# Two convolution mixers: residual added by identity products in the accumulation banks, bias and skip products cut into parts among the heads

### Which function is being tuned?

```python
# layer 0: H = 16 heads of width 8, kv = outer product of context slices
kv = jnp.einsum('bhil,bhjl->bijhl', k_, v_)
y = irfft(rfft(kv, n=2 * L) * rfft(ssm_kernel, n=2 * L))[..., :L]
out = y + kv * D[None, None, None, :, None]
out = jnp.einsum('bijhl,bhil->bjhl', out, q_)
...
# layer 1: the same form, the product of x and context, with a skip term by bias
kv = vr[:, :, :, None, :] * x2r[:, :, None, :, :]
y = irfft(rfft(kv, n=2 * L) * rfft(k, n=2 * L))[..., :L]
skip = bias.astype(jnp.float32).reshape(H, num_heads)[None, :, :, None, None]
y = y + kv * skip
out = jnp.einsum('bhijl,bhil->bhjl', y, x1r)
...
# behind each part
m = jnp.mean(x, axis=axis, keepdims=True)
v = jnp.var(x, axis=axis, keepdims=True)
return (x - m) / jnp.sqrt(v + eps)
```

### Which lines change?

The turn-back is no longer a transpose that overwrites the banks: banks 4 to 7 are opened with `xN` by a product with the identity (`begin_with_x`, two ahead of the heads and two behind them), and `oT` is added to them by products with the identity (`turn_back`). The norm behind (`norm_summed`, and `norm_and_turn` with `summed`) reads the sum from the banks. In layer 1 the products with bias are cut into four parts each and placed among the heads, the reduction of `bx1v` stands behind head 7, and GpSimd adds the skip term for heads 0 to 13, VectorE that for heads 14 and 15.

```diff
--- before.py
+++ after.py
@@ -547,7 +547,8 @@
             with sp.Fori(1, CH // 4) as i:
                 for slot in range(4):
                     load_toep(toep1, 1, 4 * i + slot, slot)
-            sp.wait_ge(sum_done, 1)
+            sp.wait_ge(skip_add, 2)
+            sp.wait_ge(sum_done, 2)
             sp.dma_start(wd1[:], w_ffn1[:, :, F_WD:F_WD + D].rearrange("f p d -> p f d")).then_inc(wd_in, 16)
             for f in range(2, FB):
                 load_ffn1(f, f % 2)
@@ -733,20 +734,41 @@
             pool.wait_ge(bx1_done, 1)
             conv_products(1, 0, 0, xTv, cT)
             conv_products(1, 1, 1, xTv, cT)
+            def scaled_products(m, j):
+                batches = slice(j * B // 2, (j + 1) * B // 2)
+                return pool.tensor_tensor(bx1v[:, m, batches, :], bx1[:, m, batches, :], xTv[:, m, batches, :], ALU.mult)
+
+            def skip_products(m, j):
+                sk = skr[:, m, j * CH * B // 2:(j + 1) * CH * B // 2].unsqueeze(2).broadcast_to([P, CH * B // 2, CI])
+                batches = slice(j * B // 2, (j + 1) * B // 2)
+                return pool.tensor_tensor(bx1[:, m, batches, :].rearrange("p b (h j) -> p (b h) j", j=CI),
+                                          cT[:, m, batches, :].rearrange("p b (h j) -> p (b h) j", j=CI), sk, ALU.mult)
+
+            scaled_products(0, 0)
+            for h in range(2, 8):
+                conv_products(1, h, h % 2, xTv, cT)
+                if h % 2 == 1:
+                    ins = scaled_products(h // 2 % 2, h // 4)
+            ins.then_inc(bx1v_done, 1)
+            for h in range(8, 11):
+                conv_products(1, h, h % 2, xTv, cT)
+            pool.wait_ge(skr_done, 1)
+            skip_products(0, 0)
+            conv_products(1, 11, 1, xTv, cT)
+            skip_products(1, 0)
+            conv_products(1, 12, 0, xTv, cT)
+            conv_products(1, 13, 1, xTv, cT)
+            skip_products(0, 1)
+            conv_products(1, 14, 0, xTv, cT)
+            skip_products(1, 1).then_inc(skip_add, 1)
+            conv_products(1, 15, 1, xTv, cT)
+            pool.wait_ge(skip_add, 1)
+            pool.wait_ge(osum_done, 4 * CH - 4)
             for m in range(DK):
-                ins = pool.tensor_tensor(bx1v[:, m, :, :], bx1[:, m, :, :], xTv[:, m, :, :], ALU.mult)
-            ins.then_inc(bx1v_done, 1)
-            with pool.Fori(1, CH // 2) as i:
-                conv_products(1, 2 * i, 0, xTv, cT)
-                conv_products(1, 2 * i + 1, 1, xTv, cT)
-
-            pool.wait_ge(skr_done, 1)
-            for m in range(DK):
-                sk = skr[:, m, :].unsqueeze(2).broadcast_to([P, B * CH, CI])
-                ins = pool.tensor_tensor(bx1[:, m, :, :].rearrange("p b (h j) -> p (b h) j", j=CI),
-                                         cT[:, m, :, :].rearrange("p b (h j) -> p (b h) j", j=CI), sk, ALU.mult)
+                ins = pool.tensor_tensor(oT[:, m, :, 0:CI * (CH - 2)], oT[:, m, :, 0:CI * (CH - 2)],
+                                         bx1[:, m, :, 0:CI * (CH - 2)], ALU.add)
             ins.then_inc(skip_add, 1)
-            pool.wait_ge(sum_done, 1)
+            pool.wait_ge(sum_done, 2)
             for f in range(2):
                 split_ffn1(f, f)
 
@@ -851,7 +873,7 @@
                 act.activation(diag[:, h, :], ident, ACT.Identity, scale=dskip[:, h:h + 1]).then_inc(diag_done, 1)
             two_at_a_time(act, NH, head)
 
-            def norm_and_turn(layer_norm, turn=True, high=False, lead=0, first_bank=0):
+            def norm_and_turn(layer_norm, turn=True, high=False, lead=0, first_bank=0, summed=False):
 
                 def deviations(j):
                     half = slice(j * B // 2, (j + 1) * B // 2)
@@ -862,7 +884,8 @@
                 act.wait_ge(ln_scale, layer_norm + 1)
                 for i in range(B // 2):
                     b = lead * B // 2 + i
-                    act.activation(xN[:, b, :], rN[:, b, :], ACT.Identity, bias=shift[:, i:i + 1],
+                    x = bank[:, 4 + b // 2, (b % 2) * D:(b % 2 + 1) * D] if summed else rN[:, b, :]
+                    act.activation(xN[:, b, :], x, ACT.Identity, bias=shift[:, i:i + 1],
                                    scale=rstd[:, b:b + 1]).then_inc(ln_x0, 1)
                 deviations(1 - lead)
                 if not turn:
@@ -884,7 +907,7 @@
             norm_and_turn(0, first_bank=4)
             for h in range(4, CH):
                 skip_diagonal(h)
-            norm_and_turn(1, high=True)
+            norm_and_turn(1, high=True, summed=True)
 
 
             def silu(i):
@@ -976,7 +999,7 @@
             for n, (k, j) in enumerate(((0, 0), (1, 0), (0, 1), (1, 1))):
                 act.wait_ge(xt_psum, 12 + n + 1)
                 act.activation(xT[:, k, j * HALF:(j + 1) * HALF], bank[:, 2 * k + j, :], ACT.Copy).then_inc(xt_act, 1)
-            norm_and_turn(4, high=True)
+            norm_and_turn(4, high=True, summed=True)
 
             def high_input(n):
                 c, w = n // 2, n % 2
@@ -1125,6 +1148,30 @@
             evac_k(0, 0, 1)
             two_at_a_time(dve, NH, head)
 
+            def summed(b):
+                return bank[:, 4 + b // 2, (b % 2) * D:(b % 2 + 1) * D]
+
+            def norm_summed(layer_norm, produced, steps):
+
+                dve.wait_ge(ln_x0, 4 * layer_norm)
+                for j in range(2):
+                    half = slice(4 * j, 4 * j + 4)
+                    dve.wait_ge(produced, steps[2 * j + 1])
+                    for b in range(4 * j, 4 * j + 4):
+                        ins = dve.bn_stats(st[:, b, :], summed(b))
+                    link(ins)
+                    for b in range(4 * j, 4 * j + 4):
+                        ins = dve.bn_aggr(mv[:, b, :], st[:, b, :])
+                    ins.then_inc(ln_var, 1)
+                    dve.wait_ge(ln_sd, 2 * layer_norm + j + 1)
+                    link(dve.reciprocal(rstd[:, half], sd[:, half]))
+                    if j == 0:
+                        dve.scalar_tensor_tensor(shift[:], mv[:, half, 0], -1.0, rstd[:, half], ALU.mult, ALU.mult)\
+                            .then_inc(ln_scale, 1)
+                for b in range(4, B):
+                    dve.scalar_tensor_tensor(xN[:, b, :], summed(b), mv[:, b, 0:1], rstd[:, b:b + 1].broadcast_to([P, D]),
+                                             ALU.subtract, ALU.mult).then_inc(ln_x1, 1)
+
             def norm(layer_norm, produced, steps, first_bank=4, lead=0, apart=False):
 
                 if layer_norm == 0:
@@ -1206,7 +1253,7 @@
                 conv_reduce(0, h, slot, xTv)
 
             two_at_a_time(dve, CH, conv0)
-            norm(1, ot_psum, [1, 2, 3, 4])
+            norm_summed(1, ot_psum, [1, 2, 3, 4])
             for j in range(2):
                 split_x(0, j)
 
@@ -1393,20 +1440,23 @@
 
             conv1(0, 0)
             conv1(1, 1)
+            with dve.Fori(1, CH // 4) as i:
+                conv1(2 * i, 0)
+                conv1(2 * i + 1, 1)
             dve.wait_ge(bx1v_done, 1)
             for m in range(DK):
                 ins = dve.tensor_reduce(skr[:, m, :], bx1v[:, m, :, :].rearrange("p b (h i) -> p (b h) i", i=CI),
                                         AX, ALU.add)
             ins.then_inc(skr_done, 1)
-            with dve.Fori(1, CH // 2) as i:
+            with dve.Fori(CH // 4, CH // 2) as i:
                 conv1(2 * i, 0)
                 conv1(2 * i + 1, 1)
             dve.wait_ge(skip_add, 1)
             dve.wait_ge(osum_done, 4 * CH)
             for m in range(DK):
-                ins = dve.tensor_tensor(oT[:, m, :, :], oT[:, m, :, :], bx1[:, m, :, :], ALU.add)
-            ins.then_inc(sum_done, 1)
-            norm(4, ot_psum, [5, 6, 7, 8])
+                dve.tensor_tensor(oT[:, m, :, CI * (CH - 2):S], oT[:, m, :, CI * (CH - 2):S],
+                                  bx1[:, m, :, CI * (CH - 2):S], ALU.add).then_inc(sum_done, 1)
+            norm_summed(4, ot_psum, [5, 6, 7, 8])
 
 
             for j in range(2):
@@ -1685,14 +1735,23 @@
             turn(0, first_bank=4)
 
 
-            def turn_back():
-
-                for b in range(B):
+            def turn_back(done, steps):
+
+                for j in range(2):
                     for l in range(DK):
-                        ins = pe.transpose(bank[:, 4 + b // 2, (b % 2) * D + l * P:(b % 2) * D + (l + 1) * P],
-                                           oT[:, l, b, :], ident)
-                    if b % 2 == 1:
-                        ins.then_inc(ot_psum, 1)
+                        if j == 0:
+                            pe.wait_ge(done, steps[l])
+                        for b in range(4 * j, 4 * j + 4):
+                            ins = pe.matmul(bank[:, 4 + b // 2, (b % 2) * D + l * P:(b % 2) * D + (l + 1) * P],
+                                            oT[:, l, b, :], ident, start=False, stop=(b % 2 == 1 and l == DK - 1),
+                                            skip_group_check=True)
```

(22 more changed lines are left out.)

### What did one profiled run look like?

The page is one execution under the profiler, slowest core; times in us unless marked ns, Lnnn a source line. Parts: engine busy times, 40 slices in busy tenths (PEclk is TensorE's granted clock), DMA queues, the critical chain, the costliest instruction groups (busy, mean ns, idle before and its releaser), DMA issues. The chain is left out here.

```text
span 839.4 us, 12705 instructions
## 1 busy us (share of the span) xinstructions
PE 780.6 (93%) x4092; PEld 599.3 (71%) x4092; DVE 538.1 (64%) x1050; ACT 359.2 (43%) x842; POOL 374.9 (45%) x339
## 2 busy tenths in 40 slices
PE   7899999999969979999999997978998896999997
PEld 5788888888834457888888885845555343688886
DVE  4666666667678965333333348679996698864535
ACT  3555555555541062323232334248997002543422
POOL 3221212123118923655555544579984885521100
PEclk9999999999988979999999998999999797999999
DMA  9310101010201014434343321000000012000001
GB/s 317 68 51 25 50 25 50 25 50 27 67 15 38 25 51 120 132 88 126 94 131 90 120 82 50 1 1 2 1 2 1 26 49 69 1 16 17 1 0 51
DMA packets 27054, 45.24 MB, mean 54 GB/s; under 512 B 3424, under 2 KB 16608, under 8 KB 26752
## 3 DMA queue, kind: packets, MB, share of 16 engines
q1 hardware_dynamic: 27008, 44.65, 17.8%
HBM read 43.45 MB, written 1.18 MB: 53 GB/s over the span
## 5 line engine op out<-in xcount | busy, mean ns | idle before, releaser
L1552 PE MATMUL bank<-xTh,ringh 128*128 128x512 f32 x420 | 169.1, 403 | 0.6 <-DVE xTl L1179 0.6
L1553 PE MATMUL bank<-xTl,ringh 128*128 128x512 f32 x420 | 165.8, 395 | 0.0
L1554 PE MATMUL bank<-xTh,ringl 128*128 128x512 f32 x420 | 165.8, 395 | 0.0
L1248 DVE TENSOR_TENSOR arena<-bank,arena 128x512 f32<-128x512 f32 x48 | 33.2, 691 | 114.8 <-ACT arena L894 105.7
L1554 PEld LDWEIGHTS bank<-xTh,ringl 128*128 128x128 f32 x420 | 79.1, 188 | 18.8
L1552 PEld LDWEIGHTS bank<-xTh,ringh 128*128 128x128 f32 x420 | 79.4, 189 | 16.7 <-issue 1.7
L1553 PEld LDWEIGHTS bank<-xTl,ringh 128*128 128x128 f32 x420 | 79.2, 189 | 15.0
L645 POOL TENSOR_TENSOR arena<-arena 128x512 f32<-128x512 f32 x48 | 62.5, 1303 | 51.9 <-DVE HTl L1252 49.3
L894 ACT ACTIVATE arena<-bank 128x512 f32<-128x512 f32 x48 | 28.7, 598 | 126.0 <-PE bank L1554 126.0
L568 POOL CAST ringh<-ring 128x768 fp32r<-128x768 f32 x15 | 12.8, 856 | 150.0 <-DMA ring<-w_attn 149.7
L1590 PE MATMUL bank<-outh,HTh 128*128 128x256 f32 x192 | 54.9, 286 | 3.0 <-DVE outl L1093 1.2
(11 more groups left out here) (284 smaller groups left out, 1939.8 us busy)
## 6 DMA issues: line engine op xcount, KB each, us to landing
ring<-w_moe SPq DMA_DIRECT2D x24, 256.0 KB, 3.0
arena<-route SPq DMA_DIRECT2D x16, 384.0 KB, 4.1
ring<-w_attn SPq DMA_DIRECT2D x15, 384.0 KB, 3.1
toep<-toep SPq DMA_DIRECT2D x32, 128.0 KB, 2.0
arena<-route SPq DMA_DIRECT2D x16, 256.0 KB, 4.2
outring<-w_down SPq DMA_DIRECT2D x24, 128.0 KB, 2.1
outring<-wo_attn SPq DMA_DIRECT2D x16, 128.0 KB, 2.0
arena<-route SPq DMA_DIRECT2D x16, 128.0 KB, 4.0
```

The source lines that it names most:

```text
L1552: pe.matmul(o, ringh[:, slot, wc], xTh[:, k, halves[j]], start=(k == 0), stop=False)
L1553: pe.matmul(o, ringh[:, slot, wc], xTl[:, k, halves[j]], start=False, stop=False)
L1554: ins = pe.matmul(o, ringl[:, slot, wc], xTh[:, k, halves[j]], start=False, stop=(k == DK - 1))
```

### How fast was the old version?

| | |
|---|---|
| time, median of 3 runs | 843.61 us (841.42 to 844.52) |
| profiled execution, its own time | 841.25 us |
| its span | 839.4 us |
| TensorE products busy | 780.6 us (93%) |
| VectorE busy | 538.1 us (64%) |
| GpSimd busy | 374.9 us (45%) |
| ScalarE busy | 359.2 us (43%) |
| mean granted TensorE clock | 0.968 of full speed |

### What was expected?

TensorE was taken to bound both convolutions between their ends, the change acting at the ends where it waits. Terms: 1.9 - 0.5 + 1.2 + 1.2 + 0.6 = 4.4 us, a little less for bank reads: 839.6 us, range 836.8 to 842.8.

### Did it help?

Run time went down by 1.0%.

The changed kernel takes 834.26 us (median of 4 runs, 833.48 to 835.06), the kernel before 843.66 us (841.42 to 844.52): ratio 0.9896, interval 0.9882 to 0.9909, 9.4 us by the medians. The forecast was 839.6 us with a range of 836.8 to 842.8, so the side was right and the size was not. In a later series the same two kernels took 833.70 us (6 runs, 831.06 to 835.94) and 842.24 us (13 runs, 841.08 to 844.62), ratio 0.9892 (0.9872 to 0.9912).

A forecast was written before the change was run, and what follows sets the result against it.

The forecast's parts named there:

- layer 1's turn-back: End of layer 1's heads: 14 heads' skip adds move from VectorE to GpSimd, so the turn-back starts some 1.9 us earlier.
- a late reduction: Layer 1's heads: the reduction, now late, gives back perhaps 0.5 us.
- layer 1's norm: Behind layer 1's turn-back: statistics start without the first two adds, the second two are gone; about 1.2 us net gain.
- layer 1's start: Ahead of head 2: GpSimd's 4.66 us shrink to a quarter, identity products fall into TensorE's idle time; gain about 1.2 us.
- 0.6 in layer 0: Layer 0 in all: two products ahead cost, doubled turn-back is set against the missing adds; gain 0.6 us net.
- The term for layer 0's start: Ahead of layer 0's heads: the two identity products run at half clock and cost about 0.4 us net.
- Layer 0's norm: Behind layer 0's heads: missing adds against the doubled turn-back, a gain of about 1 us.
- Layer 1's end: End of layer 1's heads and its norm: turn-back 1.9 us earlier, 0.5 us given back, 1.2 us gained at the norm.
- The way that the forecast had named to a slower kernel: Late GpSimd parts keep the clock halved in both doubled turn-backs, each costing 3 us more: 848 us; slower had 0.06.

### Why the prediction had the side right and the size wrong

The forecast summed 4.4 us: 1.9 at layer 1's turn-back, less 0.5 for a late reduction, 1.2 at layer 1's norm, 1.2 at layer 1's start, 0.6 in layer 0. The kernel gained 9.4 us (8.5 in a second series).

**The main cause of the gain is the combination of two things: identity products ahead of the heads, which bring TensorE back to full clock early, and a GpSimd queue that no longer makes TensorE wait afterwards.** With the bias and skip products spread but no identity products the kernel took 839.75 us; the kernel before took 842.54 us beside it. With the residual also added in the banks but all four identity products behind the heads it took 838.42 us. With two of the four moved ahead of the heads, which is the change, it took 833.70 us. This last step of 4.7 us (4.4 us when each is set against the kernel before of its own series) adds and removes no instruction and is the largest. In the traces 2.8 us of it lie at the starts of the heads and 0.8 us at their ends. But the products ahead are worth that only together with the spreading: put into the old kernel with their result thrown away they left the time where it was (842.60 against 842.54 us), and with the real residual but the old bias and skip products 841.53 us came out, which its interval does not tell from the kernel before.

**What ties the two together is seen in layer 1.** At 1.2 GHz an fp32 product of 512 columns takes about 2 us from its first start to its last end, at 2.4 GHz 1.02 us. Before, heads 0 and 1 ran at the lower level until about 659.5 us, and GpSimd's products for head 2 came at 661.9 us: two limits at almost the same place. Spreading alone shortened the way to head 2 from 12.80 to 11.55 us, products ahead alone to 12.67 us in the fastest run, both to 10.03 us. With GpSimd's products with bias alone put back in front of head 2, TensorE waited 3.42 us in the profiled run, the clock fell a second time and the kernel took 837.15 us. Three of its eight runs were as fast as the change, so this loss is not had every time.

**The step that failed is the size of the term for layer 1's start; its mechanism was right.** Forecast 1.2 us, measured 2.77 us in both traces. The forecast had read both limits but took the identity products as an overrun that only brings the full clock nearer. They took 3.39 us, and the full clock then came at about 652.9 us, half a microsecond into head 0. Before, it came about 6 us into it (659.5 against 653.47 us).

**The term for layer 0's start had the wrong sign.** Forecast was a cost of 0.4 us for two products at half clock; measured were gains of 0.63 and 1.25 us in the two profiled runs, since the full clock came at about 253.5 us and not at 256.8. The forecast charged the two products and credited nothing for the earlier clock. In all eight traces the stage goes the same way: 11.29 to 11.91 us in the five with two products ahead of the heads, 12.38 to 12.59 us in the three without. The two profiled runs of the changed kernel also differ at one place: the feed-forward of layer 0 began at full clock in one and at half clock in the other, where its start took 2.28 us more. The Trainium skill, page "TensorE: Matmul & The Clock Gate", section "What's actually happening", says that the throttled state is the default, that activity releases it, and that the phase at which activity falls makes the moment differ from run to run. The traces agree on both counts: more activity ahead, an earlier full clock; the same instructions, another moment.

**Layer 0's norm gained nothing where about 1 us was forecast.** The adds are gone, and counted from head 4 the reciprocal comes 1.28 us earlier (36.87 against 38.15 us). But the next VectorE instruction, a product of two tiny operands in SBUF, took 1.48 us instead of 0.16 to 0.21 and ended with GpSimd's subtraction. With all four identity products behind the heads, and so a later turn-back, the same instruction met no subtraction and took 0.16 us. The Trainium skill, page "SBUF — State Buffer", section "SBUF: two separate sides", states it: the port pair that VectorE and GpSimd share is "an exclusive lock, not a bandwidth split", taken by a VectorE instruction with two SBUF inputs against a GpSimd instruction that reads SBUF, and whichever comes second is blocked for the other's whole instruction. The trace agrees, with 1.3 us lost. Layer 0's sum of 0.6 us was all the same met in the first trace (0.66 us) by luck: the start's gain and the norm's miss cancelled. In the second trace it was 1.29 us.

**Layer 1's end was sized well.** From the last product of head 15 to the turn-back: 1.76 us gained, 1.9 forecast (VectorE's adds 2.36 to 0.49 us). From there to the turn behind the norm: 1.41 us, forecast 1.2. The heads lose 0.41 us to the late reduction and GpSimd's inserts, forecast 0.5. The turn-back ran at full clock as forecast. The way that the forecast had named to a slower kernel, both doubled turn-backs at half clock, was not taken (3.73 and 3.81 us, at full clock); its two costs of 3 us also reach only 845.6 us from 839.6, and nothing was named for the rest up to the 848 us stated.

**The forecast also had no term for the clock outside the changed stages.** The runs of the kernel before have mean granted clocks of 0.968 to 0.975, those of the change 0.976 to 0.988. How much the clock can be worth is shown by one kernel alone, that with the identity products and the old bias and skip products: 13 runs of the same instructions took from 833.8 us at 0.990 to 844.7 us at 0.971.

**Open.** The traces account for 6.1 us (839.4 to 833.3 us of span) and, with the changed kernel's trace of the second series, for 5.3 us. The stages from layer 0's start on, without the code between the convolutions that did not change, give 7.65 and 6.90 us. That unchanged attention and feed-forward was 1.4 and 1.8 us longer than in the trace of before. It follows the clock in all eight traces: 318.7 to 319.1 us in the four with a stretch at the lower level near 557 to 565 us, 317.3 to 317.4 us in the three without, the kernel before among them, and 315.5 us in the one without this stretch and without another near 550 us. The profiled executions of the change are the slowest of their series (835.06 and 835.94 us). The faster runs, down to 831 us, have a higher mean clock (0.988 against 0.976), but where they win it was not profiled. So about 3 us of the 9.4 are seen only in the medians and the clocks of the runs. Why the change should bring a better clock in code that it does not touch was not settled.

### What carries over to other kernels?

Ask of each wait of TensorE what it does to the clock behind it, and put work that is needed anyway (here the residual) into the wait ahead of a TensorE-bound loop; then make sure that no second wait like the 3.14 us one here follows, or the gain can be gone. When two limits end at almost the same time, test their removal together before dropping either: alone they brought 2.8 and 1.0 us, together 8.5. Compare medians of many runs together with their granted clocks, since one trace can sit at either end of an 11 us spread. Where a sum comes out right, check its terms: here a gain and a miss in layer 0 hid each other.

### What did the runs show of the hardware?

- The same instructions on one chip spread over 11 us (833.77 to 844.66 us), the fastest run at a mean granted clock of 0.990, the slowest at 0.971. TensorE is 93 to 95% busy in the kernels before and after and 94% in this one, so a busy share near full is no protection from the spread.
- Waits of TensorE of 3.14 and 3.42 us between heads were each followed by half clock within one fp32 product: the product after the first took 1.87 and 1.91 us instead of 1.02. A wait of 2.48 us at the same place, in the fastest run of the kernel with the identity products and the old bias and skip products, was not.
- An fp32 transpose of 128x128 is one instruction of TensorE and an fp32 product by the identity two: 16 transposes took 1.97 us and 32 instructions 3.73 us, both at full clock.
- Statistics read from the banks cost the same as from SBUF (four of 128x256 in 1.42 and 1.41 us), so for them reading a sum where it was accumulated is free here.
- VectorE's reciprocal (one SBUF input) ran in its usual 0.18 us while GpSimd's subtraction was under way; the product of two SBUF operands right behind it was held for 1.3 us.
